# A graph network kernel: GpSimd writes a small tile behind each indirect row transfer of two stages

**Profile.** The page is one execution under the profiler, slowest core; times in us unless marked ns, Lnnn a source line. Parts: engine busy times, 40 slices in busy tenths (PEclk is TensorE's granted clock), DMA queues, the critical chain, the costliest instruction groups (busy, mean ns, idle before and its releaser), DMA issues. The chain is left out here.

```text
span 8275.1 us, 136055 instructions
## 1 busy us (share of the span) xinstructions
PE 5072.0 (61%) x47718; PEld 4280.8 (52%) x47719; DVE 4643.3 (56%) x8890; ACT 1554.9 (19%) x3166; POOL 4379.5 (53%) x4165
## 2 busy tenths in 40 slices
PE   2555555545555532325365544999997777877876
PEld 1344333333333422224355533999997566666665
DVE  4555555545555534435354565666666566666666
ACT  1111111111111110001111142000001333333343
POOL 3666566556656645551355552555552555556562
PEclk7677667776777766665666665999998898889998
DMA  3222222222222145442100030111112333223322
GB/s 103 87 91 91 74 87 91 80 81 91 90 75 86 59 90 101 100 94 25 56 22 22 21 122 14 27 26 26 25 27 46 116 100 101 94 91 102 107 100 56
DMA packets 379302, 599.31 MB, mean 72 GB/s; under 512 B 148336, under 2 KB 308194, under 8 KB 363813
## 3 DMA queue, kind: packets, MB, share of 16 engines
q1 hardware_dynamic: 235179, 472.20, 17.8%
q0 software_dynamic: 133216, 116.93, 6.2%
q10 hardware_dynamic: 10454, 4.04, 0.2%
HBM read 517.40 MB, written 213.23 MB: 88 GB/s over the span
## 5 line engine op out<-in xcount | busy, mean ns | idle before, releaser
L340 POOL DMA_INDIRECT pay_d<-row,place x1632 | 1728.6, 1059 | 1184.5 <-issue 555.8
L443 PE MATMUL win<-onehot,val 128*128 128x128 f32 x4998 | 844.9, 336 | 268.1 <-issue 123.4
L443 PEld LDWEIGHTS win<-onehot,val 128*128 128x128 f32 x4998 | 767.7, 242 | 459.8 <-ACT onehot L356 239.5
L2010 PE MATMUL g_win<-g_hot,y_part 128*128 128x128 bf16 x14994 | 870.3, 220 | 30.3 <-DVE g_hot L2059 20.2
L2010 PEld LDWEIGHTS g_win<-g_hot,y_part 128*128 128x128 bf16 x14994 | 848.8, 98 | 44.5 <-DVE g_hot L2059 20.4
L1990 POOL DMA_INDIRECT g_x<-xg_d,g_row x459 | 579.4, 1262 | 543.7 <-PE g_win L2010 414.4
L2512 POOL DMA_INDIRECT m_from_src<-from_src_d,m_row x459 | 522.7, 1139 | 603.7 <-PE m_pre L2548 389.1
L546 DVE TENSOR_TENSOR hot<-near_dve,drel 128x896 bf16<-128x896 bf16 x357 | 222.7, 624 | 933.1 <-remote 764.3
L782 POOL DMA_INDIRECT r_x<-in_x,r_row x459 | 437.2, 953 | 438.5 <-PEq L822 245.5
L1279 POOL DMA_INDIRECT sorted_d<-s_row,s_place x459 | 444.5, 968 | 404.9 <-DVE s_place L1395 219.9
L2515 POOL DMA_INDIRECT m_from_dst<-from_dst_d,m_row x459 | 505.1, 1100 | 139.9 <-issue 133.5
(11 more groups left out here) (456 smaller groups left out, 10891.7 us busy)
## 6 DMA issues: line engine op xcount, KB each, us to landing
m_hot_t<-drow_d SPq DMA_DIRECT2D x52, 1568.0 KB
scan_d<-in_none SPq DMA_DIRECT2D x51, 1034.2 KB
lo_row<-lo_d SPq DMA_DIRECT2D x51, 1024.0 KB
m_grid<-pay_d SPq DMA_DIRECT2D x52, 882.0 KB
pay_d<-in_fill SPq DMA_DIRECT2D x51, 882.0 KB
grid<-pay_d SPq DMA_DIRECT2D x51, 882.0 KB
pay_d<-in_fill SPq DMA_DIRECT2D x51, 648.0 KB
row<-in_pay SPq DMA_DIRECT2D x51, 576.0 KB
```

The source lines that it names most:

```text
L340: pool.indirect_dma_start(a["pay_d"][:, :], bass.IndirectOffsetOnAxis(ap=place[j][:, c:c + 1], axis=0), row[j][:, c, :], None).then_inc(ro ...
L443: last = mm(win[:, :], val[u % 2][:, s, :], onehot[u % 2][:, s, :], start=(u == 0 and s == 0), stop=(u == NS - 1 and s == SUB - 1))
L2010: last = mm(win[:, h, 0:W], k.y[q][:, t, h * P:(h + 1) * P], hot[u][:, s, :], start=(t == 0 and q == 0), stop=(t == NT - 1 and q == 2))
```

**Starting point.**

| | us |
|---|---|
| median of 3 runs | 8263.1 |
| lowest, highest | 8238.47, 8263.52 |
| the profiled execution | 8276.82 |
| its span | 8275.1 |
| its mean granted TensorE clock | 0.765 |
| TensorE matmul busy (share of the span) | 5072.0 (61%) |
| VectorE busy | 4643.3 (56%) |
| GpSimd busy | 4379.5 (53%) |
| ScalarE busy | 1554.9 (19%) |

**Reference program.**

```python
# layer 1 (row = src)
seg_sum = segment_sum(edge_attr, row, N)
seg_max = segment_max(edge_attr, row, N)
...
# layer 3
x = concatenate([node_features[src], node_features[dst], edge_features], -1)
h = relu(x @ W1.T + b1)
messages = h @ W2.T + b2
agg = segment_sum(messages, dst, N)
...
```

**Patch.** Behind each indirect transfer of the two loops GpSimd now waits for its last memset, steps a semaphore, and fills a tile of its own, 128 partitions x 160 float32, that nothing reads. The first wait is met by one increment ahead of the loop. The tile lives for the whole kernel.

```diff
--- before.py
+++ after.py
@@ -60,6 +60,12 @@
     if isinstance(value, int) and value <= 0:
         return
     eng.wait_ge(sem, value)
+
+
+def rest_a_while(pool, k, rested, done):
+    pool.wait_ge(rested, done)
+    pool.sem_inc(k.pool_steps, 1)
+    pool.memset(k.idle[:, :], 0.0).then_inc(rested, 1)
 
 
 def twos(tile):
@@ -1225,6 +1231,7 @@
             sem(n) for n in ("s_nothing_set", "s_cleared", "s_ident_ready", "s_hot_ready", "s_keys_ready", "s_bc_in", "s_bc_ready",
                              "s_turned_ready", "s_lo_hot_ready", "s_cum_ready", "s_running_ready", "s_found_ready",
                              "s_place_ready", "s_starts"))
+        rested = sem("s_rested")
         sv = sec_view(z, a)
         with nc.Block() as block:
             @block.sync
@@ -1265,6 +1272,7 @@
                 pairs = scan_pairs(pool, z, k)
                 pool.wait_ge(cleared, pairs * 128 + 192)
                 pool.sem_inc(k.pool_steps, 1)
+                pool.sem_inc(rested, 1)
 
                 def body(n, m, b, j, r):
                     pool.wait_ge(place_ready, n + 1)
@@ -1278,6 +1286,7 @@
                             pool.sem_inc(k.pool_steps, 1)
                         pool.indirect_dma_start(a["sorted_d"][:, :], bass.IndirectOffsetOnAxis(ap=place[j][:, c:c + 1], axis=0),
                                                 row[j][:, c, :], None).then_inc(rows_out[j], 16)
+                        rest_a_while(pool, k, rested, n * SC + c + 1)
 
                 over_rounds(pool, z, k, body)
                 rounds = pool.value_load(k.counts_i[0:1, 0:1], min_val=1, max_val=NR)
@@ -2450,7 +2459,7 @@
         win = ps("m_win", [P, 512])[:, 0:W]
         win_s = ps("m_win_s", [P, 512])[0:D, 0:WS]
         drel_in, row_in, x_in, q_in = ([sem(f"m_{what}_in{j}") for j in range(3)] for what in ("drel", "row", "x", "q"))
-        grid_in = sem("m_grid_in")
+        grid_in, rested = sem("m_grid_in"), sem("m_rested")
         drow_in = [sem(f"m_drow_in{j}") for j in range(3)]
         marked = sem("m_marked")
         (consts_in, consts_set, free, hot_ready, turned, copied, pre_ready, added, hi_ready, left_ready, mid_ready, lo_ready, hid_used, fast_ready,
@@ -2512,9 +2523,11 @@
                         pool.indirect_dma_start(ps_x[j][:, c, :], None, a["from_src_d"][:, :],
                                                 bass.IndirectOffsetOnAxis(ap=row[j][:, c, AT_SRC:AT_SRC + 1].bitcast(i32), axis=0)
                                                 ).then_inc(x_in[j], 16)
+                        rest_a_while(pool, k, rested, (n * SC + c) * 2 + 1)
                         pool.indirect_dma_start(qs_x[j][:, c, :], None, a["from_dst_d"][:, :],
                                                 bass.IndirectOffsetOnAxis(ap=row[j][:, c, AT_DST:AT_DST + 1].bitcast(i32), axis=0)
                                                 ).then_inc(x_in[j], 16)
+                        rest_a_while(pool, k, rested, (n * SC + c) * 2 + 2)
 
                 over_rounds(pool, z, k, body, turn=8)
 
@@ -2956,6 +2969,7 @@
         k.counts_i = sb("counts_i", [1, 4], i32)
         k.win_at = sb("win_at", [1, NR * z.NBK], i32)
         k.shift = sb("shift", [1, MW])
+        k.idle = sb("idle", [P, 160])
         k.cnt_dst = sb("cnt_dst", [P, z.NT])
         k.sync_steps = sem("sync_steps")
         k.pool_steps = sem("pool_steps")
```

**After the run.** Run time went up by 0.65%.

| | before | after |
|---|---|---|
| median of 10 runs each, us | 8258.55 | 8305.95 |
| lowest, highest | 8233.48, 8272.0 | 8292.76, 8337.11 |
| the profiled execution, us | 8276.82 | 8303.63 |
| layer 3's transfers, first start to last start, us | 6422.0 to 8150.2 | 6416.5 to 8173.0 |
| GpSimd busy, us | 4379.5 | 4705.0 |

The ratio is 1.0065, with a 95% interval of 1.0049 to 1.0081 (the two medians alone give 1.0057): 0.65% slower, outside the 0.3% that I held likeliest.

What follows compares the result with a forecast made beforehand. It took the scatter as paced by the chain of DVE, PE and ACT, and GpSimd in layer 3 as mostly waiting for PE. Memsets of 151 and 303 us fit in waits; 5 to 10 us remain: 8268 us, between 8225 and 8340.

Steps and rivals of the forecast that it cites:

- range: Whole kernel: predicted 8268 us, between 8225 and 8340 us.
- likeliest case: Whole kernel: time within 0.3% of the unchanged kernel, chance 0.48.
- The memset takes 0.23 us, with its issue 0.33: GpSimd's queue: each 128x160 memset estimated at about 0.23 us plus 0.1 us for its issue.
- The scatter takes its 151 us without loss: Layer 1's scatter: 459 memsets, 151 us, fit in about 277 us of GpSimd's real waits.
- In layer 3 the memsets fit in 465 us of waits, and a late GpSimd costs nothing while its total stays under the round: Layer 3: 918 memsets, 303 us, take two thirds of the slack; their sums are wanted well into the next round.
- What is left is 5 to 10 us of GpSimd and VectorE in each other's way: On the path: some memsets stretch and some VectorE operations may start late, 5 to 10 us.
- The slower side: Layer 3: memsets stretch to 0.6 us with issue, 551 us; GpSimd sets the pace, 8350 us; slower had 0.30.
- The faster side: Transfers spaced further apart disturb VectorE less; a few tens of us come back, 8225 us; faster had 0.22.
- slower had 0.30: Whole kernel: chance 0.30 of a slower time, beside 0.48 for same and 0.22 for faster.

**Why the prediction was right in its range and wrong in its likeliest case.**

**The main cause.** The 918 memsets in layer 3 delay TensorE's results, with which they share no semaphore, and VectorE waits longer for them; the trace points to TensorE's signals, which come late while GpSimd issues row transfers back to back.

That the memsets of layer 3 cost the time is shown. The tile alone gave a ratio of 1.0000, the change in the scatter alone 0.9990, and the waits and increments without a memset 0.9919; the change gave 1.0065, the change without moving any other tile 1.0087, with memsets on one partition 1.0043, and with layer 3's memsets all behind a block's last transfer 1.0121. So it is not mainly the bytes that they write, and the memsets need not stand between transfers to cost time.

That signals come late is shown too. In 50 blocks of layer 3, a matmul that ended inside a run of transfers (less than 0.6 us apart) stepped its semaphore 1.54 us late on average, 31% of them more than 1.5 us; one that ended over 1.5 us after a run, 0.01 us late, and none of 229 more than 1.5 us. With memsets three times as wide, so that transfers lie 0.68 us apart and not 0.41, no signal was over 1.5 us late, and the kernel took 8150.93 us, 1.5% less than the unchanged one, although VectorE then waited 269 us for gathered rows.

That the memsets' cost comes by late signals is shown for kernels in groups, and is in part argued for the change alone. VectorE's waits behind late signals of TensorE, each counted up to the lateness, came to 325, 310, 311 and 304 us in the four kernels without memsets in layer 3, and to 337, 365, 434 and 354 us in the four with narrow ones: 60 us more on average, where the spans of the 50 blocks are 80 us longer. Between the unchanged and the changed kernel it is 12 of 31 us. Longer runs are not the measure of it: they went from 7.8 to 10.8 us with the change, but only to 8.2 us in the slowest kernel, with the memsets behind a block's last transfer.

**The clock's part.** In one block of the unchanged kernel that I looked at closely, VectorE, ScalarE and then TensorE ran dry behind late signals (1.19 us of matmuls in 3), and the granted clock then fell from 2.4 to 1.2 GHz. These are windows over the 50 blocks (busy times of PE, PEld, DVE, ACT, POOL; clock), of the unchanged kernel, of the changed one, and of the one with all memsets behind a block's last transfer:

```profile
6477.00:8179.00 1702.00, 1352.93 (x15698) 1109.12 (x15698) 1109.24 (x2051) 663.73 (x1650) 990.87 (x882) 0.89 0.30 98
```

```profile
6470.00:8203.00 1733.00, 1349.87 (x15698) 1116.13 (x15698) 1108.40 (x2050) 662.94 (x1650) 1191.32 (x1768) 0.88 0.30 96
```

```profile
6503.00:8290.00 1787.00, 1400.22 (x15689) 1137.12 (x15685) 1109.09 (x2050) 662.29 (x1646) 1167.30 (x1776) 0.86 0.30 93
```

VectorE's work is the same to 1 us in all three. From the first to the third the span is 85 us longer, and TensorE's matmuls take 47 us more at a lower clock. Four kernels without memsets in layer 3 (the unchanged one, the tile alone, the scatter alone, waits and increments alone) were at half clock for 369, 276, 321 and 243 us there, mean 302; four with narrow memsets for 399, 426, 485 and 451 us, mean 440. Their spans' means are 1685 and 1765 us, and TensorE's matmul times 1326 and 1386: 60 us of matmul time more, in spans that are 80 us longer. These 60 us and the 60 us of VectorE's waits overlap and can't be added.

Between the unchanged and the changed kernel alone the clock has no such part. Half-clock time is 30 us more, but TensorE's matmuls take only 8 us more of it (317 and 325 us), and 3 us less in all (1352.93 and 1349.87). The 31 us are idle time, 34 us more of TensorE's and 32 us more of VectorE's. VectorE's waits at the closing sum of a block, for TensorE's last reduction, grew by 37 us: from 3.7 us to 40.5 us, in 28 of 51 blocks. Nor do late signals alone set the half-clock time: it was 242 us in the kernel with wide memsets and no late signal, and 243 us in the one without memsets and with 272 of them.

**Step by step.**

- *The memset takes 0.23 us, with its issue 0.33.* It took 0.252 us, but the sum was mis-sized: it fills the gap that was there anyway. The median gap between transfers of layer 3 went from 305 to 411 ns, so the net delay is 0.11 us a transfer, a third of what I put.
- *The scatter takes its 151 us without loss.* Right: the change in the scatter alone gave 0.9990 (0.9973 to 1.0007).
- *In layer 3 the memsets fit in 465 us of waits, and a late GpSimd costs nothing while its total stays under the round.* The first half is right: VectorE never waited for gathered rows. The second half is the step that failed. An engine with slack isn't free if its activity delays another: here it is TensorE, which shares no semaphore with the memsets. VectorE's waits for the closing sum went from 3.7 to 40.5 us, and the 50 blocks from 1701.6 to 1732.5 us.
- *What is left is 5 to 10 us of GpSimd and VectorE in each other's way.* The wrong engine. VectorE's busy time over the 50 blocks was 1109.2 us before and 1108.4 after. The loss was 47 us by the medians, about five to nine times what I put.
- *The slower side: memsets stretched to 0.6 us take GpSimd past its slack, 8350 us.* They did not stretch. Where memsets were made three times wider and GpSimd did go past its slack, the kernel was faster, so this rival had the sign wrong.
- *The faster side: transfers further apart disturb VectorE less, 8225 us.* The idea was right and the victim was wrong: it is TensorE, and the gap of 0.41 us that this memset leaves brought no gain, where one of 0.68 us did.
- *The range, 8225 to 8340 us,* held the 8305.95 us, and that was in part luck: the loss came by a step that I had put at nothing, and the upper end stood on a rival with the wrong sign. The likeliest case, within 0.3%, had 0.48 and did not come; slower had 0.30.

**What stays open.** With the waits and increments but no memset the kernel was 0.81% faster than the unchanged one, at a higher clock (0.772 against 0.764), with GpSimd's gaps and runs unchanged (305 ns, 7.9 us). I have no cause for it, and it is as large as the change's own 0.65%: semaphore steps alone can move this kernel that much, and only the four kernels on either side, each taken by its ratio, set the memsets' cost apart from that. Nor is it shown what inside the chip holds TensorE's signals or its matmuls, why memsets behind the last transfer make more of them late, or why 0.41 us between transfers doesn't let them through and 0.68 us does. And holding VectorE for 5.6 us in each block gave 1.0076 without and 1.0081 with the change: with the hold, the change costs nothing that can be measured, which I can't derive from the counts of late signals (206 and 253) nor from VectorE's waits behind them (183 and 92 us).

**What to carry to other kernels.**

Before you call an engine's slack free, look at what the other engines do while it works: compare the recorded end of the matmuls that step semaphores with the start of whoever waits for them, inside and outside its runs. Where "issue" gaps stand in the middle of a series of matmuls that has no wait, try to spread GpSimd's indirect transfers (0.7 us between them here) before you add anything to its queue; and time more than one size, since 0.25 us of filler cost 0.65% and 0.51 us gained 1.5%.

**What I had not expected of the hardware.**

- TensorE's completions came up to 8.5 us late in the unchanged kernel, several within 0.25 us of each other, during runs of GpSimd's indirect transfers, and never more than 1.5 us late otherwise. Many were let go 1.0 to 1.4 us after the last transfer of a run had ended (129 of the 247 in the unchanged kernel).
- A memset of 160 elements on GpSimd took 252 ns on 128 partitions and 236 ns on one, and 512 ns (median) for 480 elements.
- Two kernels without memsets that differ only in waits and semaphore steps on GpSimd differed by 0.8% in time (ratios of 0.9919 with them and 1.0000 without).
